# A rebuilt prologue for a fused GroupNorm, attention and linear-attention kernel, with batches 0 and 1 each in a statistics set of its own

**Profiler page.** How to read it: one execution, slowest core, us unless ns; L and a number is a source line. 1 busy time by engine, 2 the same in 40 slices (tenths; PEclk the granted TensorE clock), 3 DMA queues, 4 the chain that set the end, 5 groups by cost and what they waited for, 6 DMA issues and landing times.

```text
span 68.6 us, 1525 instructions
## 1 busy us (share of the span) xinstructions
PE 62.8 (91%) x478; PEld 60.7 (88%) x478; DVE 47.6 (69%) x166; ACT 44.1 (64%) x130; POOL 36.5 (53%) x71
## 2 busy tenths in 40 slices
PE   2999499999999999999999999999999999999530
PEld 2987499899999998999999999999999999998430
DVE  1048554548958857959894999989968999873520
ACT  0457232536198994588979958894955897985400
POOL 5860040571818999902989255560999393843000
PEclk9999955555599999999999999999999999999999
DMA  0997600000000000000000000002000010114222
GB/s 0 239 248 258 174 1 0 0 0 0 0 0 10 5 5 0 0 0 0 10 5 0 0 0 0 0 0 76 0 10 0 0 66 10 55 35 143 79 84 76
DMA packets 3151, 2.73 MB, mean 40 GB/s; under 512 B 316, under 2 KB 3143, under 8 KB 3143
## 3 DMA queue, kind: packets, MB, share of 16 engines
q1 hardware_dynamic: 2566, 2.37, 11.5%
q10 hardware_dynamic: 576, 0.26, 1.4%
HBM read 1.58 MB, written 1.05 MB: 38 GB/s over the span
## 4 chain that ended last, share of the span: by engine, by line
PE 71%; DMA 6%; POOL 6%; DVE 4%; issue 4%; SPq 3%; ACT 2%; DVEq 0%; POOLq 0%
PE bank L1015 9%; PE bank L974 8%; PE bank L975 7%; PE bank L976 7%; PE bank L1069 6%; DMA x_all<-in_x 6%; PE bank L991 5%; PE bank L1051 5%; PE bank L1006 4%; PE bank L1022 3%; PE bank L1044 3%; PE bank L1057 2%; PE bank L1062 2%; PE bank L904 2%; DVE y_all L748 2%
## 5 line engine op out<-in xcount | busy, mean ns | idle before, releaser
L328 POOL TENSOR_TENSOR q<-q,q_inv 128x256 f32<-128x256 f32 x8 | 5.0, 623 | 7.4 <-DVE q_inv L737 7.4
L1015 PE MATMUL bank<-vals,probsT 128*128 128x129 f32 x64 | 8.5, 274 | 0.0
L276 POOL TENSOR_TENSOR rstd<-var_g,neg_half 128x2 f32<-128x2 f32 x4 | 3.2, 800 | 8.8 <-DVE var_g L632 8.8
L1015 PEld LDWEIGHTS bank<-vals,probsT 128*128 128x128 f32 x64 | 7.8, 191 | 0.0
L451 ACT ACTIVATE probs<-bank,neg_smax 128x256 f32<-128x256 f32 x16 | 6.8, 483 | 0.0
L323 POOL TENSOR_TENSOR q<-q,q_max 128x256 f32<-128x256 f32 x8 | 5.0, 625 | 3.3 <-DVE q_max L729 3.2
L312 POOL TENSOR_TENSOR hT_lo<-hT,hT_hi 128x256 fp32r<-128x256 f32 x7 | 5.1, 729 | 3.0 <-ACT hT_hi L440 3.0
L991 PE MATMUL bank<-wvo,hT 128*128 128x128 f32 x32 | 6.4, 334 | 0.0
L610 DVE BATCH_NORM_STATS2 stats<-bank 128x6 f32<-128x256 f32 x8 | 3.2, 425 | 4.4 <-PE bank L904 4.4
L446 ACT ACTIVATE uT_hi<-bank,a_bias 128x256 fp32r<-128x256 f32 x8 | 3.9, 481 | 3.5 <-PE bank L976 3.5
L689 DVE SCALAR_TENSOR_TENSOR uT_lo<-bank,a_bias,uT_hi 128x256 fp32r<-128x256 f32 x8 | 3.9, 482 | 3.0 <-ACT uT_hi L446 2.7
(11 more groups left out here) (151 smaller groups left out, 216.7 us busy)
## 6 DMA issues: line engine op xcount, KB each, us to landing
out_y<-y_all SPq DMA_DIRECT2D x8, 128.0 KB, 1.7
x_all<-in_x SPq DMA_DIRECT2D x3, 256.0 KB, 4.1
x_all<-in_x SPq DMA_DIRECT2D x2, 128.0 KB, 2.5
w<-in_L_conv_w_qkv SPq DMA_DIRECT2D x1, 192.0 KB, 2.9
wq_s<-in_L_conv_wq ACTq DMA_DIRECT2D x1, 64.0 KB, 2.5
wk_s<-in_L_conv_wk ACTq DMA_DIRECT2D x1, 64.0 KB, 2.9
wv_s<-in_L_conv_wv ACTq DMA_DIRECT2D x1, 64.0 KB, 3.3
wo_s<-in_L_conv_wo ACTq DMA_DIRECT2D x1, 64.0 KB, 3.4
```

What stands on the lines that cost most here:

```text
L328: pool.tensor_tensor(grouped(q[:, b, :]), grouped(q[:, b, :]), over_heads(q_inv[:, b, :]), ALU.mult).then_inc(q_ready, 1)
L1015: m = pe.matmul(att_ps[:, j, :], probsT[:, b % RING, k, j * P:(j + 1) * P], vals[:, b, k, :], start=(k == 0), stop=(k == J - 1))
```

**Timings so far.**

- median of three runs: 69.97 us
- the profiled execution, its own time: 70.45 us
- its span, first to last instruction: 68.6 us
- TensorE matmul busy: 62.8 us (91%), 478 records
- VectorE busy: 47.6 us (69%)
- ScalarE busy: 44.1 us (64%)
- GpSimd busy: 36.5 us (53%)
- mean granted TensorE clock: 0.925 of full speed

**Computes.**

```python
# layer 0: GroupNorm (32 groups of 4 channels), full attention over the 256 pixels, residual
h = group_norm(x) * gn_scale + gn_bias
q, k, v = h @ wq + bq, h @ wk + bk, h @ wv + bv
attn = softmax(q @ k.T * 128 ** -0.5)
x1 = (attn @ v) @ wo + bo + x
# layer 1: linear attention with 8 heads of 16 channels, residual
q, k, v = split(x1 @ w_qkv + b_qkv)
q = softmax(q, over the 16 channels of a head); k = softmax(k, over the pixels)
ctx = k.T @ v                      # per head
out = (q @ ctx) @ w_out + b_out
y = x1 + out * sigmoid(gamma) + beta
```

**Change tried.** The change rewrites the prologue and writes all lists in a new order.

- `STAT_SETS` becomes batch 0, batch 1, batches 2 and 3, batches 4 to 7. `means` has one matmul instead of two; VectorE takes the negative mean as a difference.
- Vectors needed per channel come straight into columns of `vec`, by DMAs of 128 partitions with one number each (4 early, 1 late). Vectors needed in all rows come as DMAs with a row repeated on 128 partitions (bo, gamma, bq1, b_out, beta). `early_transpose`, `late_transpose`, all diagonals and the products with ones go.
- The sigmoid is computed on full 128 x 128 tiles: exp on ScalarE, plus one on GpSimd, the reciprocal on VectorE; `wout_sig` moves from VectorE to GpSimd.
- `turn_over` takes a width. TensorE starts with 4 matmuls of zeros of 128 columns and 9 of 256, and 14 more of 256 columns stand between the steps of the prologue, in groups of 5, 1, 1, 1, 1, 1, 3 and 1.

```diff
-    STAT_SETS = [(0, 2), (2, 4), (4, 6), (6, 8)]
+    STAT_SETS = [(0, 1), (1, 2), (2, 4), (4, 8)]
...
-            for r, v in EARLY_VECTORS:
-                load_vec(r, v, early_in)
+            for n, v in ((GNS, gn_scale), (GNB, gn_bias), (BQ, bq), (BV, bv)):
+                sp.dma_start(vec[:, n:n + 1], column(v)).then_inc(columns_in, 16)
             load_x(3)
             load_x(4)
-            for r, v in LATE_VECTORS:
-                load_vec(r, v, late_in)
+            sp.dma_start(bo_b[:, :], every_row(bo)).then_inc(bo_in, 16)
             sp.dma_start(w1[:, :, :], w_qkv.rearrange("k (a c) -> k a c", a=3)).then_inc(w1_in, 16)
+            sp.dma_start(gamma_b[:, :], every_row(flat(gamma))).then_inc(gamma_in, 16)
             sp.dma_start(wout_s[:, :], w_out).then_inc(wout_in, 16)
+            sp.dma_start(bq1_b[:, :], every_row(b_qkv[0:C])).then_inc(rows_in, 16)
...
-                dve.tensor_copy(neg_mean[:, a:z], mean_ps[:, a:z]).then_inc(neg_mean_ready, 1)
+                dve.tensor_tensor(neg_mean[:, a:z], dev_ps[:, a:z], mv[:, a:z, 0], ALU.subtract).then_inc(neg_mean_ready, 1)
...
+            def val_bias_rows():
+                dve.wait_ge(val_bias_done, 1)
+                dve.wait_ge(bo_in, 16)
+                dve.tensor_tensor(val_bias[:, :], val_bias_ps, bo_b[:, :], ALU.add).then_inc(val_bias_ready, 1)
+
+            def sigmoid():
+                dve.wait_ge(sig_plus, 1)
+                dve.reciprocal(sig[:, :], sig_d[:, :]).then_inc(sig_ready, 1)
...
-            def turn_over(n):
+            def turn_over(n, width=L):
 
                 for _ in range(n):
-                    pe.matmul(rest_ps, rest[:, 0:P], rest[:, :], start=True, stop=True)
+                    pe.matmul(rest_ps[:, 0:width], rest[:, 0:P], rest[:, 0:width], start=True, stop=True)
...
-                pe.matmul(dev_ps[:, a:z], own_less_group[:, :], mv[:, a:z, 0], start=True, stop=True)
-                pe.matmul(mean_ps[:, a:z], group_neg[:, :], mv[:, a:z, 0], start=True, stop=True).then_inc(mean_done, 1)
+                pe.matmul(dev_ps[:, a:z], own_less_group[:, :], mv[:, a:z, 0], start=True, stop=True).then_inc(mean_done, 1)
...
-            turn_over(11)
+            turn_over(4, P)
+            turn_over(9)
```

More of the change, by code:

```diff
@@ L1081, in _ @@
             x_transposes(3)
-            means(0)
+            variances(0)
+            wv_transpose()
+            qk_transposes()
+            turn_over(1)
+            pe.wait_ge(var_ready, 1)
+            means(1)
+            wvo_product()
+            turn_over(1)
+            pe.wait_ge(wT_copied, 1)
+            bias_products()
             a_product()
-            early_transpose()
-            pe.wait_ge(xT_copied, 2)
+            variances(1)
             x_transposes(4)
-            variances(0)
@@ L1088, in _ @@
             pe.wait_ge(xT_copied, 3)
             x_transposes(5)
-            wv_transpose()
-            pe.wait_ge(var_ready, 1)
-            means(1)
-            bias_products()
-            pe.wait_ge(xT_copied, 4)
+            turn_over(1)
+            pe.wait_ge(var_ready, 2)
+            means(2)
+            val_product(0)
+            a_bias_product()
+            turn_over(1)
+            u_product(0)
+            variances(2)
             x_transposes(6)
-            wvo_product()
@@ L1097, in _ @@
             pe.wait_ge(xT_copied, 5)
             x_transposes(7)
-            variances(1)
-            a_bias_product()
-            val_product(0)
-            pe.wait_ge(a_bias_ready, 1)
-            late_transpose()
-            pe.wait_ge(var_ready, 2)
-            means(2)
-            u_product(0)
+            turn_over(3)
             pe.wait_ge(val_ready, 1)
             val_product(1)
-            variances(2)
-            val_bias_rows()
+            s_product(0)
+            u_product(1)
@@ L1111, in _ @@
+            turn_over(1)
             pe.wait_ge(val_ready, 2)
             val_product(2)
-            pe.wait_ge(u_lo_ready, 1)
-            u_product(1)
-            s_product(0)
-            pe.wait_ge(val_ready, 3)
-            val_product(3)
             means(3)
+            val_bias_product()
             pe.wait_ge(u_lo_ready, 2)
             u_product(2)
-            pe.wait_ge(xT_copied, 7)
             s_product(1)
+            variances(3)
+            p_transposes(0)
+            val_product(3)
@@ L1123, in _ @@
+            s_product(2)
+            u_product(3)
+            att_product(0)
+            p_transposes(1)
             pe.wait_ge(val_ready, 4)
             val_product(4)
-            variances(3)
-            s_product(2)
-            p_transposes(0)
-            u_product(3)
-            pe.wait_ge(val_ready, 5)
-            val_product(5)
-            pe.wait_ge(var_ready, 4)
-            sigmoid_rows()
-            p_transposes(1)
-            att_product(0)
-            pe.wait_ge(u_lo_ready, 4)
@@ new lines, in _ @@
+            u_product(4)
+            att_product(1)
+            p_transposes(2)
+            kT_product(0)
+            pe.wait_ge(u_lo_ready, 5)
+            qv_product(0)
+            p_transposes(3)
+            s_product(4)
+            y_bias_product()
+            pe.wait_ge(v_ready, 1)
+            u_product(5)
+            val_product(5)
+            pe.wait_ge(y_bias_ready, 1)
+            x1_transposes(1)
+            att_product(2)
+            s_product(5)
+            pe.wait_ge(val_ready, 6)
@@ new lines, in _ @@
+            k_transposes(0)
+            qv_product(1)
+            x1_transposes(2)
+            pe.wait_ge(k_ready, 1)
+            val_product(6)
+            att_product(3)
+            p_transposes(4)
+            pe.wait_ge(v_ready, 2)
+            u_product(6)
+            ctx_product(0)
+            kT_product(1)
+            val_product(7)
+            pe.wait_ge(x1_ready, 4)
+            att_product(4)
+            pe.wait_ge(u_lo_ready, 7)
+            qv_product(2)
+            p_transposes(5)
```

613 lines of the change are left out of this document (271 added, 342 removed).

**Forecast.** Bound: TensorE, at half clock from about 8.5 to 18.7 us, with a late first chain. 5.5 + 0.2 - 0.1 - 0.5 = 5.1 us off 70.45 gives 65.35, forecast 64.9 as median; range 63.2 to 67.4.

**After the run.** The edit saved 7.6% of the run time.

Four runs of the changed kernel took 64.32, 65.09, 65.67 and 64.41 us, median 64.75; the kernel before, beside them, had a median of 70.84 us. The ratio, 0.924 with a 95% interval of 0.910 to 0.938, is that of the executions that were not slowed (64.32, 65.09 and 64.41 us against 69.88 and 69.97), and therefore not that of the two medians. The forecast was 64.9 us.

The account below looks back on a forecast made before the run.

Parts of the forecast that it names:

- the clock and the order, about half each: Prologue: first scores of batch 0 start 7.0 us earlier, half from the clock and half from the order of steps.
- The first fillers: Start of TensorE's list: new zero matmuls take 2.35 us, the 11 removed 2.34, so no gain and no cost.
- The chain of the first set: Prologue steps from batch 0's statistics to its first scores, which were to start at 11.95 us instead of 18.95.
- the place: Equal work done in both TensorE lists: row at 26.28 us before, 20.75 predicted; gain up to there 5.5 us.
- Behind it, 0.2: After the compared point, one f32 product less (`y_bias_rows`, 0.22 us) was to gain 0.2 us.
- The column loads: Loads of one number per partition ahead of batches 4 and 5: delay 0.9 us, cost to TensorE 0.1 us.
- the rival: slow x loads: Column loads at their 3.1 us upper bound delay batches 4 and 5, TensorE waits 2.2 us: 67.1 us; chance 0.11.
- Later waits of TensorE, 0.5: TensorE waits for VectorE after the step-by-step estimate ends: cost 0.5 us, bounds 0 and 1.5.
- the walk: Step-by-step timing of the new lists with the old rows' durations, at full clock after 5.1 us.
- The reciprocal: New VectorE step on 128 numbers for the sigmoid, priced at about 0.88 us.
- this rival: The clock falls again at about 8.5 us in the prologue, costing 1.6 us: 66.5 us; chance 0.26.
- the slower case: Prologue work, fillers included, runs at half speed for longer; over 2% slower than before, 71.4 us or more; chance 0.06.

Follow-up runs that it names:

- e9: The kernel before with 16 fillers in its old prologue, plus four list moves bringing the first set forward; 67.61 us, against 67.34 without the moves.
- e6b: The changed kernel without the 4 narrow matmuls of zeros at the very start, second run; 64.3 us median.
- a0: The changed kernel as it is, run again beside others on one chip; 64.98 us median.
- e3b: The changed kernel with batches 0 and 1 in one set of statistics again; 65.12 us against 64.98 for the changed kernel on the same chip.
- e5: The changed kernel with eight more unread column loads ahead of the loads of batches 4 and 5; 69.75 us.
- e1: The changed kernel without the 14 matmuls of zeros between the prologue's steps, the 13 at the start kept; 68.25 us.
- e4: The changed kernel with each of the 14 matmuls of zeros between the prologue's steps replaced by a transpose of the identity; 65.02 us.
- e10: The changed kernel without the 4 narrow starting matmuls of zeros and with GpSimd's x_plus_bias(1) moved behind h_low(4); 64.62 us, ratio 0.925.

**Why the prediction was right, point by point.**

- **The bound was the clock and the order, about half each: right.** The split of the 7.0 us at the first scores was put at half and half; the runs give 3.0 by the clock alone and 3.4 by the new lists alone. In the end time the clock alone is 2.8 us of some 6. What the prediction calls the order is in good part less work on TensorE's list: moving steps alone bought nothing (e9).
- **The first fillers, "no gain, no cost": wrong.** Two steps of it failed. A filler of 128 columns was priced at 0.107 us, half of one of 256; but 13 fillers take from 1.25 to 4.20, 0.227 us each, and the 11 wide ones before from 1.25 to 3.77, 0.229 each, so a narrow one takes as long as a wide one in these first microseconds. And the transposes were not waiting for x until 3.77, as I read from the earlier trace rows; they stood behind 11 fillers, with x there by 3.34 (e6b). The start was 0.43 us late, and that was absorbed by 8.0, where VectorE's list decides.
- **The chain of the first set: right to 0.3 us.** Predicted and measured: `var_g` 6.75 and 6.95; power 7.5 and 7.61; `h_norm` 8.4 and 8.41; high part 9.2 and 9.37; low part 9.85 and 9.89; first u product 9.9 and 10.15; first scores 11.95 and 11.97; the wait until 14.85 ends at 14.81; `h_norm` of batch 4 19.85 and 19.88; the place 20.75 and 20.91. Part of this agreement is luck: the chain starts 0.38 us late (`bn_stats` at 4.82 for 4.44), the power took 0.57 us for 0.70, and the clock was lifted at 4.6 in this execution; in a0 the same u product stands at 10.71. What it was put down to was partly wrong: that batch 0 has a set of its own gives nothing that can be told from zero (e3b). The new lists come out the same with a pair set.
- **The gain to the place, 5.5: measured 5.37. Behind it, 0.2: measured 0.63**, since a wait on the last rows went too.
- **The column loads, 0.1: right in effect, wrong in mechanism.** I priced packets of the DMA engines at 27 ns, 0.9 us in all. The trace shows SyncE's issues: four columns from 2.19 to 4.12 where four rows took from 2.19 to 3.46, so batches 4 and 5 are issued 0.66 us later, and land in time for 8.55. The rule on small pieces of the Trainium skill, "DMA: Bandwidth & Descriptors", Specifications, would have put the price on the engines. In e5 they are at 3 and 1 tenths, so no run here shows that price. What e5 does bear out is the price of the rival: slow x loads cost several us, by way of the clock.
- **Later waits of TensorE, 0.5: not there.** Beyond the two waits that the walk already held, the middle is full (4.97 to 5.00 of 5.00 in each stretch of 5 us from 20 to 55). The reciprocal was priced at 0.88 and took 0.94 us, in a gap: the row maximum behind it starts at 17.93, just when the scores it reads are done.
- **The sum.** 5.1 us were forecast from execution to execution; the two profiled ones differ by 6.13. The terms left out or overpriced are the 0.5 of waits, 0.1 of columns and 0.4 behind the place, less 0.1 at the place. By medians the forecast was 0.15 us off, and that closeness is partly luck: the gain between the profiled executions was put 1.0 us too low, but the execution profiled after lies 0.43 below its median, while that of before lay 0.48 above.
- **The rivals.** The clock did not fall; e1 and e5 show two ways in which it would have stayed or gone down, at 68.25 and 69.75 us, more than the 66.5 I gave. That the 14 fillers are there decides (e1); that they have to stand "where waits are" was not tested, since no run moved them. By the rule on transposes of the Trainium skill, "TensorE: Matmul & The Clock Gate", Part 4, this rival was the likelier one, and e4 went against that rule. In the slower case I counted 24 fillers of 256 columns; the lists have 23, nine of them ahead of the first transpose.

**What to carry to other kernels.**

When TensorE's spacing shows half speed in a stretch of small, waiting steps, cheap matmuls between them may bring back more than they take, in the old order as in the new one: here 14 of them bring 3.2 us and, in the old order, 16 bring 2.8. Once the clock is up, ask whether TensorE still waits, and count the fillers as work: where its list is full, moving steps bought nothing here. And when a local wait is removed by holding another engine's list, follow that list to its next consumer before counting the gain.

**What was not expected of the hardware.**

- The granted clock of the records reads 1.00 where the spacing is that of 1.2 GHz: in the first microseconds of every profile here, and in e1 until 17.6 us. The spacing of back-to-back matmuls is the safer witness.
- The same kernel is lifted to full speed at about 4.6 us in one execution (after) and about 6.2 in another (a0).
- A 128-column matmul of zeros (type F32R) took as long as a 256-column one while the engine was at half speed (0.23 us each, by the start of the row behind them). No run shows the two at full speed.
- Loads of one number per partition are issued every 0.475 us on SyncE, and whole 128-row tiles in the same slots (5.62 and 6.09 in after); four loads of one row took 0.32 us each.
- `h_norm` on VectorE takes 0.77 us beside `x_plus_bias` on GpSimd and 0.41 without it (e10), the same instruction on the same form.
